# A selection stage that pipelines its gathered batches and its whole products another way

## What was changed

Batches go in turns: 48 turns and one more to finish. A turn n has the scores of gathered batch n, the transposes, weighted product, scaling and transpose back of batch n - 1, the key transposes of batch n + 1, and at most one whole product, whose second half (scaling, transposes, weighted product) also comes one turn later. Whole products thus fill turns 0 to 43. Scores of G and D have a bank each (2 and 3); the weighted product of D goes to bank 4, where the weights of both kinds are transposed. The scaled result gets its own buffer `sO`. The ring has four buffers; the fourth lies in `XTh` and `XTl`, in the part that holds the first tiles' input, and is filled once the first query pairs are computed. Output halves are placed in separate turns. The rest of the diff renames the ring's semaphores, which the earlier stages share. The old loops, shown above, are left out of the diff.

```diff
-        LAG = 2
-        RB = 3
+        RB = 4
+        FETCHED = [16 * ring_uses(k, XGR) * sum(x[:-1] == "moe" for x in stages) for k in range(RB)]
...
-        KV = sb("KV", [P, RB * BG, 2 * P], F32, s_ctx)
+        KV = sb("KV", [P, (RB - 1) * BG, 2 * P], F32, s_ctx)
...
-        sP = sb("sP", [P, LAG + 1, BG // 2, P], F32, s_ctx)
+        sP = sb("sP", [P, 2, BG // 2, P], F32, s_ctx)
+        sO = sb("sO", [P, BG // 2, P], F32, s_ctx)
...
-            BATCHES += [batch_] + WHOLE[len(WHOLE) * g_ // len(GATHERED):len(WHOLE) * (g_ + 1) // len(GATHERED)]
-        NBAT = len(BATCHES)
+            BATCHES += [batch_] + WHOLE[g_:g_ + 1]
...
+        TURNS = len(GATHERED) + 1
...
+        def ring(n, m):
+            if n % RB < RB - 1:
+                return KV[:, BG * (n % RB) + m, :]
+            k, half = m // 2 % 2, DENSE // 2 * (m % 2)
+            return (XTh, XTl)[m // 4][:, k, HT * half:HT * (half + 1)].bitcast(F32)
...
-                pe.wait_ge(s_oe, LAST_OF[t] + 1)
-                pe.wait_ge(s_x, OUT_NO[t])
+                if half == 0:
+                    pe.wait_ge(s_oe, NUMBER["G", t, TB - 1] + 1 if kind == 0 else NUMBER[[x for x in WHOLE if x[1] == t][-1]] + 1)
+                    pe.wait_ge(s_x, OUT_NO[t])
                 for h in range(HN * half, HN * (half + 1)):
                     i = pe.matmul(ps[:, 7, 0:D], oT[:, kind, h, :], swo[:, h, :], start=h == 0, stop=h == NHQ - 1)
-                if half == 1:
-                    i.then_inc(s_y, 1)
+                i.then_inc(s_y, 1)
...
+            def turn_keys(n):
+                pe.wait_ge(rows_in[n % RB], FETCHED[n % RB] + 16 * BG * (n // RB + 1))
+                pe.wait_ge(s_kte, landed(GATHERED[n]))
                 for k in range(BG):
...
+                    i = pe.transpose(ps[:, k // 4, (k % 4) * P:(k % 4 + 1) * P], ring(n, k)[:, 0:P], ident[:])
                     if k % 4 == 3:
                         i.then_inc(s_kt, 1)
...
+            turn_keys(0)
+            for n_ in range(TURNS):
+                now, last = gathered(n_), gathered(n_ - 1)
+                now_d, last_d, older_d = whole(n_), whole(n_ - 1), whole(n_ - 2)
+                if now:
+                    t, b = now[1:]
+                    pe.wait_ge(s_kte, landed(now) + 2)
+                    pe.wait_ge(s_qe, PAIR_NO["half", t // 2, HN - 1] + 1)
+                    if last:
+                        pe.wait_ge(s_nm, 3 * NUMBER[last] + 1)
+                    first = P * (t % 2) + b * GT * BG
+                    for k in range(BG):
+                        i = pe.matmul(ps[GR * (k % 2):GR * (k % 2 + 1), 2, k // 2 * P:(k // 2 + 1) * P],
+                                      qT[:, t // 2 % 2, first + k * GT:first + (k + 1) * GT, :].rearrange("p t h -> p (t h)"),
+                                      KT[:, k, :], start=k < 2, stop=k >= BG - 2)
+                    i.then_inc(s_s, 1)
+                if last:
+                    pe.wait_ge(s_ex, NUMBER[last] + 1)
+                    if older_d:
+                        pe.wait_ge(s_oe, NUMBER[older_d] + 1)
+                    for j in range(BG // 2):
+                        i = pe.transpose(ps[:, 4, j * P:(j + 1) * P], sP[:, 0, j, :], ident[:])
+                    i.then_inc(s_pt, 1)
+                if gathered(n_ + 1):
+                    turn_keys(n_ + 1)
+                if last:
+                    pe.wait_ge(s_pte, NUMBER[last] + 1)
+                    if n_ >= 2:
+                        pe.wait_ge(s_oe, NUMBER[gathered(n_ - 2)] + 1)
+                    for k in range(BG):
+                        i = pe.matmul(ps[GR * (k % 2):GR * (k % 2 + 1), 5, k // 2 * P:(k // 2 + 1) * P],
+                                      sPT[:, k // 2, GR * (k % 2):GR * (k % 2 + 1)], ring(n_ - 1, k)[:, P:2 * P],
+                                      start=k < 2, stop=k >= BG - 2)
+                    i.then_inc(s_o, 1)
+                for at in (OUT_G, OUT_D):
+                    if (n_, 1) in at and n_ < TURNS - 1:
+                        output(at[n_, 1], 1)
+                if last_d:
+                    count, wide = groups(last_d)
+                    pe.wait_ge(s_p, WNUM[last_d] + 1)
                     for j in range(count * wide // P):
...
+                        i = pe.transpose(ps[:, 4, j * P:(j + 1) * P], sP[:, 1, j, :], ident[:])
                     i.then_inc(s_pt, 1)
...
+                if now_d:
+                    count, wide = groups(now_d)
+                    t, h0 = now_d[1:3]
+                    pe.wait_ge(s_kte, 2)
+                    pe.wait_ge(s_qe, PAIR_NO["dense", t // 2, (h0 + count - 1) // 2] + 1)
+                    if last_d:
+                        pe.wait_ge(s_nm, 3 * NUMBER[last_d] + 1)
+                    for h in range(count):
+                        i = pe.matmul(ps[:, 3, wide * h:wide * (h + 1)], qD[:, h0 + h, P * (t % 2):P * (t % 2 + 1)], dK[:, 0:wide],
+                                      start=h == 0, stop=h == count - 1)
+                    i.then_inc(s_s, 1)
+                if n_ in PAIR_AT:
+                    pe.wait_ge(s_qe, PAIR_NO[PAIR_AT[n_]])
+                    queries(PAIR_AT[n_], 6)
+                if last:
+                    pe.wait_ge(s_oc, n_)
                     for j in range(BG // 2):
...
+                        i = pe.transpose(ps[:, 5, j * P:(j + 1) * P], sO[:, j, :], ident[:])
                     i.then_inc(s_ot, 1)
...
+                if (n_, 0) in OUT_D:
+                    output(OUT_D[n_, 0], 0)
+                if last_d:
+                    blocks = last_d[1] + 1
+                    pe.wait_ge(s_pte, NUMBER[last_d] + 1)
+                    for h in range(last_d[3]):
+                        for k in range(blocks):
+                            i = pe.matmul(ps[:, 4, P * h:P * (h + 1)], dV[:, k, :], sPT[:, blocks * h + k, :],
+                                          start=k == 0, stop=k == blocks - 1)
                     i.then_inc(s_o, 1)
...
+                if n_ in DENSE_PAIR_AT:
+                    pe.wait_ge(s_qe, PAIR_NO[DENSE_PAIR_AT[n_]])
+                    queries(DENSE_PAIR_AT[n_], 6)
+                if (n_, 0) in OUT_G:
+                    output(OUT_G[n_, 0], 0)
+                    if n_ == TURNS - 1:
+                        output(OUT_G[n_, 1], 1)
...
+            turned_keys(0)
+            for n_ in range(TURNS):
+                now, last = gathered(n_), gathered(n_ - 1)
+                now_d, last_d = whole(n_), whole(n_ - 1)
+                if gathered(n_ + 1):
+                    turned_keys(n_ + 1)
+                if now:
+                    exponentials(now, 0)
+                if n_ in PAIR_AT:
+                    queries(PAIR_AT[n_], 6)
+                if last:
+                    t, b = last[1:]
+                    s.wait_ge(s_ot, n_)
+                    if t > DENSE and b == 0:
+                        s.wait_ge(s_y, 2 * OUT_NO[t - 1] + 2)
+                    s.copy(oT[:, 0, :, b * GT * BG:(b + 1) * GT * BG],
+                           ps[:, 5, :].rearrange("p (t h) -> p h t", h=NHQ)).then_inc(s_oe, 1)
+                if now_d:
+                    exponentials(now_d, 1)
+                if last_d:
+                    t, h0, count = last_d[1:]
+                    s.wait_ge(s_o, NUMBER[last_d] + 1)
+                    if t >= 1:
+                        s.wait_ge(s_y, 2 * OUT_NO[t - 1] + 1 + (h0 >= HN))
+                    s.copy(oT[:, 1, h0:h0 + count, :].rearrange("p h t -> p (h t)"), ps[:, 4, 0:P * count]).then_inc(s_oe, 1)
+                if n_ in DENSE_PAIR_AT:
+                    queries(DENSE_PAIR_AT[n_], 6)
...
+            def inverse(batch, at):
+                count, wide = groups(batch)
+                v.wait_ge(s_ex, NUMBER[batch] + 1)
+                if at == 0:
+                    v.wait_ge(s_oc, GNUM[batch])
+                else:
+                    v.wait_ge(s_p, WNUM[batch])
+                v.reciprocal(srs[:, at, 0:count], ssum[:, at, 0:count]).then_inc(s_rs, 1)
+            def largest(batch, at):
+                count, wide = groups(batch)
+                masked = sP[:, at].rearrange("p m k -> p (m k)")[:, 0:count * wide].rearrange("p (m k) -> p m k", k=wide)
+                v.wait_ge(s_nm, 3 * NUMBER[batch] + 1)
+                v.tensor_reduce(smx[:, at, 0:count], masked, AX_X, ALU.max).then_inc(s_nm, 1)
+                v.wait_ge(s_nm, 3 * NUMBER[batch] + 2)
+                v.tensor_scalar(snm[:, at, 0:count], smx[:, at, 0:count], -SSC, None, ALU.mult).then_inc(s_nm, 1)
+            def result(t):
+                v.wait_ge(s_y, 2 * OUT_NO[t] + 2)
+                v.tensor_tensor(X[:, t, :], ps[:, 7, 0:D], X[:, t, :], ALU.add).then_inc(s_x, 1)
+            for n_ in range(TURNS):
+                now, last = gathered(n_), gathered(n_ - 1)
+                now_d, last_d, older_d = whole(n_), whole(n_ - 1), whole(n_ - 2)
+                if now and now[2] == 0 and now[1] + 1 < TILES:
+                    indices(now[1] + 1)
```

(124 more changed lines are left out.)

111 lines of the change are left out of this document (9 added, 102 removed).

## The program it belongs to

```python
def _L1_attn_ref(x, wq_idx, wk_idx, w_iw, wq, wk, wv, wo):
    TOPK = 32
    NEG = -1e+30
    ...
    vals, idx = jax.lax.top_k(I, TOPK)
    valid = vals > NEG / 2
    q = (x @ wq).reshape(B, S, H, hd)        # H = 16 heads, hd = 128
    k = x @ wk
    v = x @ wv
    gather = jax.vmap(lambda kk, ii: kk[ii])
    k_sel, v_sel = (gather(k, idx), gather(v, idx))
    scores = jnp.einsum('bthd,btkd->bhtk', q, k_sel) * hd ** (-0.5)
    scores = jnp.where(valid[:, None], scores, NEG)
    p = jax.nn.softmax(scores, axis=-1)
    o = jnp.einsum('bhtk,btkd->bthd', p, v_sel)
    return o.reshape(B, S, H * hd) @ wo
```

## Where the time went without the edit

| | us |
|---|---|
| time, median of 3 runs (lowest to highest) | 2750.67 (2750.53 to 2757.86) |
| the profiled execution, its own time | 2752.46 |
| its span in the trace | 2750.7 |
| TensorE matmuls busy | 2380.7 (87%) |
| VectorE busy | 1708.6 (62%) |
| ScalarE busy | 1342.6 (49%) |
| GpSimd busy | 1101.9 (40%) |

### Its profile

The page is one execution under the profiler, slowest core; times in us unless marked ns, Lnnn a source line. Parts: engine busy times, 40 slices in busy tenths (PEclk is TensorE's granted clock), DMA queues, the critical chain, the costliest instruction groups (busy, mean ns, idle before and its releaser), DMA issues. The chain is left out here.

```text
span 2750.7 us, 44842 instructions
## 1 busy us (share of the span) xinstructions
PE 2380.7 (87%) x15863; PEld 1839.5 (67%) x15863; DVE 1708.6 (62%) x3437; ACT 1342.6 (49%) x2719; POOL 1101.9 (40%) x997
## 2 busy tenths in 40 slices
PE   4976899899998985979989898898879988888799
PEld 4864555555555544857877776677668877776588
DVE  7547774766847817556557988979735454445443
ACT  3433346354454453433249868767644443434232
POOL 2542112102102102554317646636356666767232
PEclk9987999999999995989999999999989999999999
DMA  5233000000000004242000000000043233323200
GB/s 167 76 110 91 15 14 23 23 21 12 22 11 21 5 6 136 81 141 89 1 14 1 1 8 1 1 8 7 3 135 92 85 96 91 102 85 100 85 9 24
DMA packets 79653, 138.63 MB, mean 50 GB/s; under 512 B 27072, under 2 KB 48280, under 8 KB 78544
## 3 DMA queue, kind: packets, MB, share of 16 engines
q0 software_dynamic: 26512, 74.12, 9.0%
q1 hardware_dynamic: 52928, 61.64, 7.1%
HBM read 114.51 MB, written 20.94 MB: 49 GB/s over the span
## 5 line engine op out<-in xcount | busy, mean ns | idle before, releaser
L1501 ACT ACTIVATE PT<-ps 128x512 f32<-128x512 f32 (+3 forms) x640 | 298.5, 537 | 306.6 <-PE ps L1263 306.2
L2392 POOL DMA_INDIRECT KV<-kv_scratch,sidx x384 | 365.2, 951 | 199.6 <-issue 129.4
L35 PE MATMUL ps<-KIh,qih 128*128 128x512 f32 (+2 forms) x640 | 247.5, 387 | 50.5 <-DVE Isc L1936 41.1
L1379 DVE TENSOR_REDUCE xn<-ps 128x1 f32<-128x512 f32 x384 | 241.0, 683 | 35.8 <-PE ps L1248 33.5
L1996 POOL TENSOR_TENSOR part_sum<-part_sum,rlp 128x1024 f32<-128x1024 f32 (+7 forms) x120 | 210.4, 1753 | 85.8 <-ACT rlp L1831 84.7
L1936 DVE SCALAR_TENSOR_TENSOR Isc<-ps,iw,Isc 128x1024 f32<-128x1024 f32 (+7 forms) x216 | 208.7, 966 | 51.1 <-ACT ps L1855 45.7
L36 PE MATMUL ps<-KIl,qih 128*128 128x512 f32 (+2 forms) x640 | 239.5, 374 | 0.0
L37 PE MATMUL ps<-KIh,qil 128*128 128x512 f32 (+2 forms) x640 | 238.9, 373 | 0.0
L1855 ACT ACTIVATE ps<-ps,iwa 128x1024 f32<-128x1024 f32 (+7 forms) x240 | 197.9, 857 | 47.8 <-PE ps L37 47.1
L2306 ACT ACTIVATE sP<-sP,snm 128x128 f32<-128x128 f32 (+2 forms) x256 | 110.4, 432 | 188.5 <-DVE snm L2377 188.5
L35 PEld LDWEIGHTS ps<-KIh,qih 128*128 128x128 f32 x640 | 123.9, 194 | 95.7 <-issue 74.3
(11 more groups left out here) (362 smaller groups left out, 6636.3 us busy)
## 6 DMA issues: line engine op xcount, KB each, us to landing
cs<-in_rope SPq DMA_DIRECT2D x20, 512.0 KB, 4.1
ycomb<-y_rows SPq DMA_DIRECT2D x16, 512.0 KB, 5.5
w1raw<-in_w SPq DMA_DIRECT2D x14, 512.0 KB, 6.8
KV<-kv_scratch,sidx POOLq DMA_INDIRECT x384
xn_rows<-xnr SPq DMA_DIRECT2D x8, 512.0 KB, 4.9
w2raw<-in_w SPq DMA_DIRECT2D x14, 256.0 KB, 7.0
wir<-in_wi SPq DMA_DIRECT2D x1, 2176.0 KB, 9.9
X<-in_x SPq DMA_DIRECT2D x1, 2048.0 KB
```

The lines of the kernel that those rows point to most:

```text
L35: pe.matmul(out, lhs[0], rhs[0], start=start, stop=False)
L1379: v.tensor_reduce(part, o, AX_X, ALU.max).then_inc(a_free, 1)
L1501: s.activation(PT[:, rnd % 2, hh, lo:CH], ps[:, BANK[kind, u, j, r, hh % 2], lo:CH], ACT.Exp, scale=SCALE).then_inc(a_exp, 1)
L2392: g.indirect_dma_start(KV[:, BG * (k % RB) + m, :], None, a["kv_scratch"], bass.IndirectOffsetOnAxis(sidx[:, t % 2, at:at + 1], 0)).then_i ...
```

## Measured

Run time went down by 1.4%.

The changed kernel takes 2714.9 us (median; 2708.0 to 2717.9) against 2750.9 us: a ratio of 0.986, 95% interval 0.984 to 0.988, so 36 us less. Beside the kernel before once more it had 0.987 (0.985 to 0.989).

A forecast was written before the change was run, and what follows sets the result against it. GpSimd's gathers bound the selection stage at 10.3 us a turn, TensorE just under at 9.3. From 2047, 47 turns end near 2531, the last addition near 2538 instead of 2592.5: 55 us less, so 2696 us, between 2674 and 2724.

The forecast's parts named there:

- The main cause, the ring: GpSimd's gathers: the fourth ring buffer and even turns take most of its 62.8 us of buffer waits, except the first.
- The own result buffer: TensorE's wait for the scaled result: own buffer and work placed after scaling take most of the 30.5 us.
- The stall that the order adds: Rigid order within a turn, with exponentials, scaling and bank 4's three users: up to 0.3 us of stall a turn.
- The prediction's way to the other side: TensorE's slack becomes serial VectorE and ScalarE waits, 2.3 us a turn; turn 11.6 us, time 2762 us; slower had 0.04.
- The bounding engine: Selection stage: GpSimd's eight gathers, at most 10.3 us a turn, set the pace just above TensorE's 9.3 us.
- The tail: After 47 turns, ending near 2531: last transposes, product, output and addition end near 2538, against 2592.5 before.

## Looking back

### Why the prediction was right

Predicted were 2696 us, in a range of 2674 to 2724; measured were 2714.9. The direction and the range held. The gain was 36 us and not 55. A turn is one gathered batch, the time from the first weighted product to the last divided by 47.

- **The main cause, the ring: right.** The prediction named GpSimd's 62.8 us of waits for a free buffer and gave the fourth buffer a share. It is most of the gain: put alone into the kernel before, the fourth buffer gives 2720.8 us, 30 of the 36 us. With three buffers a buffer's round (eight gathers at 1.25 us, 2.7 us until the rows are there, key transposes, scores, weighted product) takes longer than the old order leaves between freeing a buffer and wanting its next rows. The turn was 11.20 us and fell to 10.52, and TensorE's 23.3 us of waiting for rows, in 11 places, vanished. A part that the prediction did not have came along: TensorE's granted clock rose from 0.98 to 1.00, and the same 3835 products kept it busy for 446.7 us instead of 458.0. The Trainium skill (Perfetto Trace Analysis, Optimization Strategy) says that the same gap repeating on the engine that should be saturated can mean too few buffers; here it was so, with the number that the single part shows.
- **The own result buffer: cause wrong in part.** The prediction put the 30.5 us of waiting for the scaled result beside a buffer shared with the transposed weights, and expected an own buffer and the work placed behind the scaling to take them away. The wait did fall, to 1.8 us, but sharing had not caused it: with the own buffer alone in the old order the wait stays at 31.8 us and the time at 2748.6 us. In the old order VectorE needs 0.69 us for the scaling and mostly starts it 0.7 us after the product, behind the maximum of the next scores. The new order has VectorE waiting at the scaling when the product ends, and gives TensorE other products meanwhile. The own buffer is what lets it: with the result in the shared buffer again, the new order takes 2761.8 us.
- **The stall that the order adds: under-sized.** The prediction allowed up to 0.3 us a turn, for exponentials, scaling and bank 4, which has three users. TensorE waited 0.68 us in 44 turns, 29.9 us in all, for the copy of the transposed weights, because VectorE masks the next scores first. This eats the 29 us saved on the scaled result: one wait was traded for another. The turn was 10.56 us instead of 10.3, 12 us over 47 turns. With copy and mask exchanged the kernel takes 2698.1 us. Bank 4 cost little: the transposes of the weights waited 4.0 us in all until ScalarE had copied a whole product out of it. The prediction's way to the other side, 2.3 us of serial waits a turn, was the right kind of wait at nearly three times its size: all of TensorE's idle time is 0.81 us a turn.
- **The bounding engine: wrong.** The prediction let GpSimd's gathers set a turn, at 10.3 us against TensorE's 9.3. The 9.3 is a slip: 445 us were divided by 48 turns, but they were measured in 510 us, which hold 45.5 turns of 11.20 us. TensorE is busy for 9.75 us a turn, before and after (458.0 and 458.4 us in 47 turns), and GpSimd's eight gathers take 10.0. So waits of 0.3 us a turn are enough to make TensorE the slower one. With half of the gathers left out the changed kernel takes 2708.5 us, 6 us less: TensorE with its waits sets the turn. Only once the copy comes first do the gathers count (2698.1 to 2677.6 us).
- **The tail: under-sized.** The prediction gave the last transposes, product, output and addition 7 us. From the start of the last weighted product to the end of the last addition they took 13.6 us: 3.0 us until the output could start, 10.2 us of output, 0.4 us of addition. The output alone took more than was allowed for everything, and more than its 7.1 us in the kernel before, since the granted clock was 0.70 on average in it instead of 1.00. First the changed kernel, then the kernel before:

```profile
2541.74 1.07 PE L2198 MATMUL ps<-XTl,xn 128*64 128x128 f32 x8
...
2543.61 1.11 PE L2228 MATMUL ps<-ident,sO 128*128 128x128 f32 x4 [0.80 <-DVE sO L2401]
...
2545.39 10.19 PE L2144 MATMUL ps<-swo,oT 128*128 128x256 f32 x32 [0.67 <-ACT oT L2314]
...
2555.62 0.42 DVE L2363 TENSOR_TENSOR X<-ps,X 128x256 f32<-128x256 f32 x1 [12.07 <-PE ps L2144]
```

```profile
2584.92 7.14 PE L2143 MATMUL ps<-swo,oT 128*128 128x256 f32 x32 [0.61 <-DVE X L2380]
```

The two under-sized terms, 12 and 7 us, are the 19 us between forecast and measurement. That no more was missing is in part luck: the turn of 10.3 us was the price of an engine that does not set it, and TensorE's 9.75 us and 0.81 us of waits happen to come near it.

### What to carry to other kernels

Read a buffer's round and not only the engines' sums: time until it is free, refill at the issuing engine's pitch, landing, and the work until it is free again; if the order doesn't leave that long between freeing a buffer and wanting its next content, one more buffer is worth more than a new order (30 of 36 us here; new order and own buffer together about 4), and an order that frees late and wants early makes it indispensable (2938.8 us with three). Before a buffer is blamed for a wait, ask whether the operation waited for would have run earlier with another one: here an own buffer alone changed nothing, because VectorE came to the 0.69 us of scaling late and TensorE had nothing to do meanwhile. Before two engines' sums are compared, see that both are per turn of the same length: a busy time belongs to the window it was measured in. In an in-order queue the operation that another engine waits for goes ahead of the one with slack; that exchange of two VectorE instructions gave 17 us.

### What the runs showed of the hardware

With three buffers in the new order TensorE waited for rows in 42 turns, 4.4 us on average and 8.2 at most, and its granted clock fell: 0.82 of full speed between 2300 and 2500 us, where the changed kernel had 1.00. In the first kernel the median 128x128 matmul of the weighted product took 421 ns over the whole run, in the second 273. From the first to the last weighted product TensorE was busy for 529.5 us instead of 458.4, with the same work. That fits waits that are paid twice, once as idle time and once in a lower clock, and these 71 us are part of why this kernel took longer than expected.

```profile
2300.00:2500.00 200.00, 140.87 (x1009) 117.98 (x1008) 67.90 (x158) 57.55 (x193) 96.64 (x103) 0.82 0.23 67
```

```profile
2300.00:2500.00 200.00, 185.87 (x1562) 156.91 (x1561) 110.65 (x243) 88.37 (x289) 147.18 (x155) 1.00 0.35 103
```

(Window, length, busy time of TensorE, its weight loads, VectorE, ScalarE and GpSimd, granted clock, DMA share and rate; first the kernel with three buffers, then the changed one.)

The changed kernel's tail has a lower clock too. TensorE waited 0.8 us for the copy of the weights, 0.8 us for the scaled result and 0.7 us for its copy by ScalarE; the granted clock was 0.50 in the last 3.4 us before the output and 0.70 on average in it, and the 32 matmuls of the output took 10.19 us:

```profile
2542.00:2545.40 3.40, 1.93 (x13) 1.13 (x9) 0.69 (x1) 0.59 (x1) 0.00 (x0) 0.50 0.00 0
2545.40:2555.60 10.20, 10.18 (x32) 8.04 (x32) 0.00 (x0) 0.00 (x0) 0.00 (x0) 0.70 0.00 0
```

In the kernel with half of the gathers left out TensorE had the same waits at this place, but the clock stayed at 1.00 and the output took 7.17 us. What decides between the two is not shown. The Trainium skill (TensorE: Matmul & The Clock Gate, What's actually happening) has an idle array at 1.2 GHz and a busy one at 2.4; granted clocks of 0.50 and 1.00 are these two levels. The 421 ns of a single matmul are 1.54 times 273 and not twice, so its time does not go by the clock alone.

A gather's issue had a median of 0.95 us and 0.30 us to the next in every kernel, whatever its target, and with half of them left out the median from issue to landing was 2.8 us.
